# Second graph layer of a four-layer network: row normalisation moved to ScalarE, another order of the work in each slot, and GpSimd's softmax operations first in its slots

### What is the reference?

```python
# x: (64, 128, 128) = batch, nodes, features; after the first layer:
x = layernorm(x + L0(x, adj))                 # row statistics over the features
# second layer
A_hat = A_norm * dinv[:, None] * dinv[None, :]
agg = einsum('nm,bmd->bnd', A_hat, x)
h   = relu(batchnorm(agg.reshape(-1, d) @ W1.T + b1, g1, be1))   # 256 wide, mean and var over all rows
out = batchnorm(h @ W2.T + b2, g2, be2)
x   = layernorm(x + out.reshape(b, n, -1))
# third layer: attention over 256 edges, softmax per source node
e  = leaky_relu(Xq[:, src] + Xq[:, dst]) . a + log(A0[src, dst] + EPS)
m  = segment_max(e, src);  ex = exp(e - m[src]);  attn = ex / segment_sum(ex, src)[src]
Y  = segment_sum(attn * Xv[:, dst], src);  x = layernorm(x + Y @ W_out.T)
```

### Which lines change?

In the first pass the row statistics are aggregated by VectorE (`bn_aggr`), GpSimd adds epsilon and raises to the power -0.5, and the rows of three of a group's four parts are normalised by ScalarE and those of the fourth by GpSimd; VectorE makes ScalarE's shift at the head of its next slot. TensorE's slot becomes turn, multiply by W1, aggregate. The depth is four slots. The coefficients of both batch norms take the root from GpSimd's power, those of the first pass for both halves in one chain. In the second pass TensorE waits for each half of the hidden layer by itself, and VectorE counts a group after it has evicted the next. In the attention GpSimd's two softmax operations stand ahead of the row normalisation in its slot.

```diff
-def batch_coef(nc, v, act_wait, chain, stats, gamma, beta, scale, shift, tmp, rec_sem, root_sem):
-    chain(nc.vector.bn_aggr(tmp[:, 0:2], stats))
-    chain(nc.vector.tensor_scalar(tmp[:, 2:3], tmp[:, 1:2], EPS_NORM, None, ALU.add))
-    nc.vector.reciprocal(tmp[:, 3:4], tmp[:, 2:3]).then_inc(rec_sem, 1)
-    v.wait_ge(root_sem, act_wait)
-    chain(nc.vector.tensor_tensor(scale, gamma, tmp[:, 4:5], ALU.mult))
-    chain(nc.vector.tensor_tensor(tmp[:, 5:6], tmp[:, 0:1], scale, ALU.mult))
-    chain(nc.vector.tensor_tensor(shift, beta, tmp[:, 5:6], ALU.subtract))
+def batch_coef(nc, v, pool_root, chain, stats, gamma, beta, scale, shift, mv, tmp, spread):
+    for t, s in enumerate(stats):
+        last = chain(nc.vector.bn_aggr(mv[:, t, :], s), wait=t == len(stats) - 1)
+    nc.vector.tensor_scalar(tmp[:, 0, :], mv[:, :, 1], EPS_NORM, None, ALU.add).then_inc(spread, 1)
+    v.wait_ge(pool_root, 1)
+    chain(nc.vector.tensor_tensor(scale, gamma, tmp[:, 1, :], ALU.mult))
+    chain(nc.vector.tensor_tensor(tmp[:, 2, :], mv[:, :, 0], scale, ALU.mult))
+    chain(nc.vector.tensor_tensor(shift, beta, tmp[:, 2, :], ALU.subtract))
...
-        DEPTH = 5
+        DEPTH = 4
+        ON_ACT = GB - 1
...
                 def slot(i, parity):
                     if live(i, 0):
-                        hold(pool, turned, i - 1, passed)
+                        wait(pool, turned, i - 1)
                         nc.gpsimd.tensor_tensor(hsum[:, parity, :], f32(H[:, HI, i, :]), f32(H[:, LO, i, :]),
                                                 ALU.add).then_inc(summed, 1)
                     if live(i, 2):
-                        hold(pool, counted, i - 1, passed)
-                        hold(pool, normed, i - 3, passed)
-                        group_stats(nc, pool, S, ln[:, parity, :, :], i - 2, halves, passed)
+                        g = i - 2
+                        var = mv[:, g * GB:(g + 1) * GB, 1]
+                        pool.wait_ge(gathered, g + 1)
+                        nc.gpsimd.tensor_scalar(var, var, EPS_NORM, None, ALU.add).then_inc(guarded, 1)
+                        pool.wait_ge(guarded, g + 1)
+                        nc.gpsimd.tensor_tensor(var, var, power[:, :], ALU.pow).then_inc(ready, 1)
+                        pool.wait_ge(ready, g + 1)
+                        for b in range(ON_ACT, GB):
+                            x, n = group4(X[:, g, :])[b], g * GB + b
+                            nc.gpsimd.tensor_scalar(x, x, mv[:, n, 0:1], mv[:, n, 1:2], ALU.subtract,
+                                                    ALU.mult).then_inc(normed_p, 1)
                 slots(DEPTH, slot)
+                pool.wait_ge(spread, 1)
+                nc.gpsimd.tensor_tensor(tmp[:, 1, :], tmp[:, 0, :], power[:, 0:2], ALU.pow).then_inc(root, 1)
             @block.vector
             def _(v):
-                def slot(i, parity):
-                    u = (parity + 1) % 2
+                def judge(g, t):
+                    v.wait_ge(kept, 2 * g + t + 1)
+                    nc.vector.bn_stats(st1[:, t, g, :], pre1[:, t, g, :]).then_inc(judged, 1)
+                def slot(i, parity):
+                    if live(i, 3):
+                        c = slice((i - 3) * GB, (i - 2) * GB)
+                        v.wait_ge(ready, i - 2)
+                        nc.vector.scalar_tensor_tensor(out=below[:, c], in0=mv[:, c, 0], scalar=-1.0, in1=mv[:, c, 1],
+                                                       op0=ALU.mult, op1=ALU.mult).then_inc(shifted, 1)
                     if live(i, 2):
                         v.wait_ge(turned, i - 1)
-                        add_and_count(nc, v, X, ps[:, 1, :], stats, i - 2, added, counted)
-                    if live(i, 3):
-                        v.wait_ge(rooted, i - 2)
-                        nc.vector.reciprocal(ln[:, u, 3, :], ln[:, u, 3, :]).then_inc(ready, 1)
-                        v.wait_ge(ready, i - 2)
-                        for b, x in enumerate(group4(X[:, i - 3, :])):
-                            last = nc.vector.tensor_scalar(x, x, ln[:, u, 0, b:b + 1], ln[:, u, 3, b:b + 1],
-                                                           ALU.subtract, ALU.mult)
-                        last.then_inc(normed, 1)
-                    if live(i, 5):
-                        for t in range(2):
-                            v.wait_ge(kept, 2 * (i - 5) + t + 1)
-                            nc.vector.bn_stats(st1[:, t, i - 5, :], pre1[:, t, i - 5, :]).then_inc(judged, 1)
+                        nc.vector.tensor_tensor(X[:, i - 2, :], ps[:, 1, :], X[:, i - 2, :], ALU.add).then_inc(added, 1)
+                        v.wait_ge(added, i - 1)
+                        for b, x in enumerate(group4(X[:, i - 2, :])):
+                            last = nc.vector.bn_stats(stats[:, (i - 2) * GB + b, :], x)
+                        last.then_inc(counted, 1)
+                        gather_rows(nc, v, mv, stats, i - 2, counted, gathered)
+                    if live(i, 4):
+                        judge(i - 4, 0)
+                        judge(i - 4, 1)
                 slots(DEPTH, slot)
+                batch_coef(nc, v, root, Chain(v, chs), [st1[:, t, :, :].rearrange("p g s -> p (g s)") for t in range(2)],
+                           m.vec[:, V_G1:V_G1 + 2], m.vec[:, V_BE1:V_BE1 + 2], m.bn1[:, 0, :], m.bn1[:, 1, :], mv1, tmp, spread)
...
-                act.wait_ge(made, 1)
                 def slot(i, parity):
                     u = (parity + 1) % 2
+                    if live(i, 3):
+                        act.wait_ge(shifted, i - 2)
+                        for b in range(ON_ACT):
+                            x, n = group4(X[:, i - 3, :])[b], (i - 3) * GB + b
+                            last = nc.scalar.activation(x, x, ACT.Identity, bias=below[:, n:n + 1], scale=mv[:, n, 1:2])
+                        last.then_inc(normed, 1)
                     if live(i, 4):
-                        wait(act, wide, 2 * (i - 5))
-                        act.wait_ge(agged, i - 3)
-                        nc.scalar.activation(agg[:, parity, :], ps[:, 0, :], ACT.Copy).then_inc(copied, 1)
-                    if live(i, 5):
                         for t in range(2):
-                            act.wait_ge(wide, 2 * (i - 5) + t + 1)
-                            nc.scalar.activation(pre1[:, t, i - 5, :], ps[:, 2 * u + 2 + t, :], ACT.Identity,
+                            act.wait_ge(wide, 2 * (i - 4) + t + 1)
+                            nc.scalar.activation(pre1[:, t, i - 4, :], ps[:, 2 * parity + 2 + t, :], ACT.Identity,
                                                  bias=m.vec[:, V_B1 + t:V_B1 + t + 1]).then_inc(kept, 1)
-                    if live(i, 2):
-                        act.wait_ge(halves[3], i - 1)
-                        nc.scalar.activation(ln[:, parity, 3, :], ln[:, parity, 2, :], ACT.Sqrt, bias=eps[:, 0:1],
-                                             scale=1.0 / D).then_inc(rooted, 1)
+                    if live(i, 3):
+                        act.wait_ge(agged, i - 2)
+                        nc.scalar.activation(agg[:, u, :], ps[:, 0, :], ACT.Copy).then_inc(copied, 1)
-                    if live(i, 4):
-                        pe.wait_ge(normed, i - 3)
-                        wait(pe, copied, i - 4)
-                        mm_each(nc, ps[:, 0, :], X[:, i - 4, :], m.ahat[:, :]).then_inc(agged, 1)
-                    if live(i, 5):
-                        pe.wait_ge(copied, i - 4)
-                        wait(pe, kept, 2 * (i - 6))
-                        for t in range(2):
-                            nc.tensor.matmul(ps[:, 2 * u + 2 + t, :], whole(m, "L1W1", t), agg[:, u, :],
-                                             start=True, stop=True).then_inc(wide, 1)
                     if live(i, 1):
                         pe.wait_ge(summed, i)
@@ -888,6 +879,19 @@
                         for b, o in enumerate(group4(ps[:, 1, :])):
                             last = nc.tensor.transpose(o, hsum[:, u, b::GB], m.ident[:, :])
                         last.then_inc(turned, 1)
+                    if live(i, 4):
+                        pe.wait_ge(copied, i - 3)
+                        wait(pe, kept, 2 * (i - 5))
+                        for t in range(2):
+                            nc.tensor.matmul(ps[:, 2 * parity + 2 + t, :], whole(m, "L1W1", t), agg[:, parity, :],
+                                             start=True, stop=True).then_inc(wide, 1)
+                    if live(i, 3):
+                        pe.wait_ge(normed, i - 2)
+                        pe.wait_ge(normed_p, i - 2)
+                        wait(pe, copied, i - 3)
+                        mm_each(nc, ps[:, 0, :], X[:, i - 3, :], m.ahat[:, :]).then_inc(agged, 1)
                 slots(DEPTH, slot)
...
+            @block.gpsimd
+            def _(pool):
+                nc.gpsimd.memset(power[:, :], -0.5).then_inc(made2, 1)
+                pool.wait_ge(made2, 1)
```

(156 more changed lines are left out.)

### What did one profiled run look like?

The page is one execution under the profiler, slowest core; times in us unless marked ns, Lnnn a source line. Parts: engine busy times, 40 slices in busy tenths (PEclk is TensorE's granted clock), DMA queues, the critical chain, the costliest instruction groups (busy, mean ns, idle before and its releaser), DMA issues. The chain is left out here.

```text
span 889.7 us, 12620 instructions
## 1 busy us (share of the span) xinstructions
PE 772.6 (87%) x4589; PEld 648.3 (73%) x4589; DVE 549.2 (62%) x1304; ACT 446.6 (50%) x784; POOL 233.7 (26%) x459
## 2 busy tenths in 40 slices
PE   2998988898999999678867699898779999999994
PEld 1898756677888787455522577687769999899993
DVE  4466797776676676589857678696713333343333
ACT  1233885565666664445566477533643444434441
POOL 1033452211000000277400777232301211212112
PEclk9899999998999999879989699998979999999998
DMA  4321700000000000000000000000000000000001
GB/s 148 95 79 32 215 0 1 1 0 1 1 1 1 1 0 1 0 1 1 1 1 0 1 1 2 1 1 1 1 2 1 13 25 25 13 25 13 24 25 36
DMA packets 14653, 17.54 MB, mean 20 GB/s; under 512 B 1152, under 2 KB 10112, under 8 KB 14464
## 3 DMA queue, kind: packets, MB, share of 16 engines
q1 hardware_dynamic: 14592, 16.74, 6.2%
HBM read 12.54 MB, written 4.19 MB: 19 GB/s over the span
## 5 line engine op out<-in xcount | busy, mean ns | idle before, releaser
L662 ACT ACTIVATE gates<-ps,lbias 128x512 f32<-128x512 f32 (+1 forms) x252 | 149.4, 636 | 99.1 <-PE ps L111 92.7
L610 POOL TENSOR_TENSOR H<-hf,H 128x512 fp32r<-128x512 f32 (+1 forms) x36 | 51.7, 1435 | 235.8 <-DVE H L690 235.8
L109 PE MATMUL ps<-H,lstm 128*128 128x512 f32 (+1 forms) x252 | 95.4, 379 | 6.8 <-ACT gates L662 4.7
L110 PE MATMUL ps<-H,lstm 128*128 128x512 f32 (+1 forms) x252 | 93.5, 371 | 0.0
L111 PE MATMUL ps<-H,lstm 128*128 128x512 f32 (+1 forms) x252 | 93.3, 370 | 0.0
L1388 ACT ACTIVATE f_h<-ps 128x512 f32<-128x512 f32 x96 | 57.4, 598 | 69.8 <-PE ps L111 66.2
L130 DVE TENSOR_TENSOR f_a<-ps,f_a 128x512 fp32r<-128x512 f32 x32 | 22.1, 691 | 94.7 <-ACT f_a L123 94.7
L109 PE MATMUL ps<-hs,lstm 128*128 128x512 f32 (+1 forms) x144 | 55.1, 383 | 21.0 <-DVE hs L693 21.0
L681 DVE TENSOR_TENSOR hf<-gates,tanc 128x512 f32<-128x512 f32 (+1 forms) x72 | 66.9, 930 | 3.4 <-ACT tanc L649 2.6
L109 PEld LDWEIGHTS ps<-H,lstm 128*128 128x128 f32 x252 | 48.6, 193 | 19.2 <-ACT gates L662 8.2
L704 DVE TENSOR_TENSOR ig<-gates 128x512 f32<-128x512 f32 (+1 forms) x36 | 22.0, 611 | 65.0 <-ACT gates L662 65.0
(11 more groups left out here) (228 smaller groups left out, 1895.7 us busy)
## 6 DMA issues: line engine op xcount, KB each, us to landing
xt<-in_xt SPq DMA_DIRECT2D x16, 256.0 KB, 2.7
out<-f_res SPq DMA_DIRECT2D x16, 256.0 KB, 2.3
lraw<-in_lstm_w SPq DMA_DIRECT2D x1, 2048.0 KB, 8.8
late_raw<-in_late_w SPq DMA_DIRECT2D x1, 768.0 KB, 4.3
whole<-in_whole_w SPq DMA_DIRECT2D x1, 576.0 KB, 4.1
gnn<-in_gnn_w SPq DMA_DIRECT2D x1, 192.0 KB, 2.4
row_i<-in_src SPq DMA_DIRECT2D x1, 128.0 KB, 4.1
row_i<-in_dst SPq DMA_DIRECT2D x1, 128.0 KB, 3.8
```

The lines of the kernel that those rows point to most:

```text
L109: nc.tensor.matmul(out, wh, xh, start=start, stop=False)
L110: nc.tensor.matmul(out, wh, xl, start=False, stop=False)
L610: nc.gpsimd.tensor_tensor(lo_, L.cols(hf[:, q, 0:L.n]), f32(hi_), ALU.subtract).then_inc(H_done, 1)
L662: nc.scalar.activation(gates[:, q, g, 0:L.n], ps[:, 4 * q + g, 0:L.n], ACT.Tanh if g == 2 else ACT.Sigmoid, bias=m.lbias[:, col:col + 1]). ...
```

### How long did it take before?

| what | value |
| --- | --- |
| time, median of 3 runs | 891.35 us (891.24 to 892.74) |
| the profiled execution | 891.9 us, its span 889.7 us |
| PE busy | 772.6 us, 87% of the span |
| DVE busy | 549.2 us, 62% |
| ACT busy | 446.6 us, 50% |
| POOL busy | 233.7 us, 26% |

### What was expected?

The prediction took VectorE to bound the first pass before, and a 3.8 us cycle of VectorE and GpSimd after. Gains of 1.5 + 0.5 + 3.5 less 1 made 4.5 us, so 886.8 us, between 883.5 and 890.0.

### What happened to the run time?

Slower: a run takes 2.0% more time than it did.

The changed kernel takes 908.99 us (median of 4 runs, 908.52 to 910.95) against 891.3 us before (median of 4 runs, 889.39 to 892.74): a ratio of 1.0201, 95% interval 1.0182 to 1.022. It is 18 us slower. The profiled execution took 910.95 us, its span 908.8 us.

A forecast was written before the change was run, and what follows sets the result against it.

The forecast's parts named there:

- a cycle between VectorE and GpSimd: First pass: VectorE's next shift waits for GpSimd's power of the same group, making a slot 3.8 us, a gain of 0.1 us.
- the pass and its coefficients: First pass: 1 us gained by shorter slots, and 1.5 us allowed with the drain and coefficient chain included.
- VectorE's wait for the power: First pass: the shift heading VectorE's next slot waits for GpSimd's power; aggregation start to power end was put at 1.92 us.
- some 0.3 us for the shift and the semaphores: First pass: the part of the 3.8 us cycle allowed for VectorE's shift and the semaphores together.
- A shorter drain and a single chain of coefficients: End of the first pass: with these savings the gain of 1 us was allowed as 1.5 us.
- The second pass: Products start one activation earlier, but the last two groups are counted after the end and the root is slower: 0.5 us gained.
- The second softmax: Attention: GpSimd multiplies first, ready near 599.7; of TensorE's 4.59 us stop, 3.5 us gained, slower clock after it included.
- The first softmax: Attention: GpSimd waits for VectorE's scan before normalising a group that TensorE needs; 1 us lost.
- The way to a slower kernel that was named: First pass: cycle through GpSimd grows to 4.4 us a group, costing 8 us, kernel near 895 us; chance of slower 0.07.

### Why was the prediction wrong?

The prediction had 886.8 us and measured was 909.0 us. The main cause is a cycle through three engines in the first pass of the second layer. The change puts TensorE's product with W1 behind the turn of the next group, the turn waits for the PSUM bank that VectorE's addition of the same slot empties, ScalarE evicts the product, and VectorE takes the column statistics of that very product at the end of the slot, ahead of the next addition. So a slot lasts as long as all links in a row: 5.53 us, where it was 3.92 us. With the product put back ahead of the turn, and nothing else, the slot was 4.03 us and the kernel took 894.1 us; with the column statistics taken one slot later instead, the slot was 3.56 us and the kernel took 884.8 us. The first pass, from GpSimd's first sum to the last column statistics, took 71.5 us before and 93.5 us after, and 76.2 and 70.5 us in these two.

Point by point:

- The forecast was that a slot of the first pass is set by a cycle between VectorE and GpSimd (addition, row statistics, aggregation, power, shift) of 3.8 us, and that the pass and its coefficients gain 1.5 us. This step failed: they lost 21.0 us. The named cycle is there and fits in 3.57 us, the distance of the first additions, when there are no column statistics yet. But it is not the longest. The prediction counted VectorE's wait for the power and put the wait of the column statistics for ScalarE's eviction at nothing, without a reason. In the changed kernel VectorE stood there for 1.16 us in a slot at full clock, and TensorE 2.20 us before the turn.
- The shift was counted among some 0.3 us for the shift and the semaphores. It took 0.97 us beside GpSimd's sum, in seven slots, and 0.14 us where no sum ran. With the shift made by GpSimd the slot was 4.62 us, the first pass 81.2 us and the kernel 897.5 us, 11.5 us less than the changed one. So 12.3 of the 22.0 us that the first pass lost went with the shift moved, and 9.7 us stayed. The stretch needs the cycle, though: in both kernels in which the cycle was opened the shift took 0.14 us with VectorE still making it, because GpSimd's sum fell at another time, and the one with the column statistics a slot later had lost the whole excess and was 7.6 us faster than the kernel before.
- A shorter drain and a single chain of coefficients were to save a little. They did: from the last addition to the last column statistics it took 10.7 us instead of 11.8, and the chain took 2.65 us instead of 3.65.
- The second pass was to gain 0.5 us. It gained 1.3 us, and the root by GpSimd behind it cost 0.3 us; 1.0 us in all.
- The second softmax was to gain 3.5 us, with the multiplication right behind the reciprocal. The second half of the attention gained 3.7 us (74.5 to 70.8), but the multiplication ended 2.4 us behind the reciprocal and not 0.8 us, since GpSimd first made a power that had waited for VectorE. TensorE's stop fell by 2.5 us, from 4.59 to 2.07; 0.8 us came behind it, where the granted clock of the next 7.6 us was 0.78 instead of 0.65, and 0.3 us ahead of it. The size was right, the way to it only in part, and that the term came so near is in part luck.
- The first softmax was to lose 1 us, and the first half of the attention lost 0.7 us; GpSimd waited there 2.18 us for VectorE's scan, as forecast. With the new softmax order alone in the kernel before, the two halves took 85.8 and 70.8 us, as in the whole change; that kernel's time, 890.6 us, was 0.9986 of before (0.9969 to 1.0002), too near to it to be told from the scatter.
- The way to a slower kernel that was named, a cycle through GpSimd that grows to 4.4 us, had the right stage and the wrong engine: GpSimd stood idle for 2.03 us of a slot, waiting for VectorE.

Of the 5.53 us of a slot, then, 0.91 us are the shift with its stretch, and about 1.1 us more over the 3.56 us of the open pipeline are the cycle without it. Four slots in which TensorE was granted a clock below 1.00 had no stretch and took 6.01 to 6.77 us, where a slot without stretch took 4.69 us at full clock. What stays open is the +2.2 us in the first layer of the profiled execution: no run isolates it, and a kernel with only the attention's order changed had +1.9 us there.

### What carries over to other kernels?

When the order of work in a pipeline's slots is changed, list for every wait in a slot which slot its producer runs in, and follow it round all engines until it comes back to the same engine. A ring that closes within one slot makes the slot at least the sum of its links, however idle each engine is: here, at full clock, no engine was busy for more than 4.13 of 5.52 us. One slot of lag at a wait of the ring opens it, at the price of one slot more at the end: with the column statistics a slot later the slot went from 5.53 to 3.56 us. An order of one engine's work that takes a link out of the ring opens it too: with the product ahead of the turn it was 4.03 us.

### What did the runs show of the hardware?

GpSimd's power is dear by the element: 1.04 us for 128x4, 0.71 us for 128x2 and 0.56 us for 128x1, so that the root of a batch norm with one column took 0.56 us where the reciprocal and the square root before it took 0.16 and 0.20. The three rows, from the changed kernel's timeline:

```profile
413.71 1.04 POOL L813 TENSOR_TENSOR c_mv<-c_mv,c_power 128x4 f32<-128x4 f32 x1
```

```profile
472.45 0.71 POOL L821 TENSOR_TENSOR c_tmp<-c_tmp,c_power 128x2 f32<-128x2 f32 x1 [7.70 <-DVE c_tmp L758]
```

```profile
507.61 0.56 POOL L924 TENSOR_TENSOR c_tmp<-c_tmp,c_power 128x1 f32<-128x1 f32 x1 [33.26 <-DVE c_tmp L758]
```

And a VectorE operation on four elements in each partition took 0.97 us instead of 0.14 us where it began 0.30 us behind a GpSimd operation of 1.26 us, and ended only with it (411.38 and 411.37 us). The same was seen in the attention of the changed kernel, where the shift took 0.64 us beside GpSimd's subtraction of 128x256 and 0.13 us elsewhere; both ended within 0.02 us of each other:

```profile
612.73 0.73 POOL L1049 TENSOR_TENSOR se<-se,s_top 128x256 f32<-128x256 f32 x1 [1.87 <-DVE s_top L1201]
612.84 0.64 DVE L1275 SCALAR_TENSOR_TENSOR e_below<-mv 128x4 f32<-128x4 f32 x1
```
